# 16-head attention: the probabilities are divided by their sums on GpSimd before the transposes, not the head outputs after them

**Profile.** The page is one execution under the profiler, slowest core; times in us unless marked ns, Lnnn a source line. Parts: engine busy times, 40 slices in busy tenths (PEclk is TensorE's granted clock), DMA queues, the critical chain, the costliest instruction groups (busy, mean ns, idle before and its releaser), DMA issues. The chain is left out here.

```text
span 1937.9 us, 34883 instructions
## 1 busy us (share of the span) xinstructions
PE 1737.8 (90%) x11889; PEld 1414.0 (73%) x11889; DVE 1059.4 (55%) x2932; ACT 959.2 (49%) x2488; POOL 281.9 (15%) x248
## 2 busy tenths in 40 slices
PE   4999999848999999699985899999999489999997
PEld 3777778737888888569975677777776377888885
DVE  5666666544422321124434778888786366666654
ACT  3656555625222222122324777777776156655653
POOL 3111112021312211000001001110111411111100
PEclk9999999978999999899995999999998699999999
DMA  6545555433110110313226333434332355555552
GB/s 205 160 144 163 162 166 166 131 115 130 44 66 12 53 44 1 114 38 127 97 79 173 93 95 103 111 77 97 93 89 45 132 183 159 163 167 153 163 148 82
DMA packets 129183, 220.20 MB, mean 114 GB/s; under 512 B 12397, under 2 KB 47690, under 8 KB 129098
## 3 DMA queue, kind: packets, MB, share of 16 engines
q1 hardware_dynamic: 129098, 219.09, 37.7%
HBM read 153.96 MB, written 65.08 MB: 113 GB/s over the span
## 5 line engine op out<-in xcount | busy, mean ns | idle before, releaser
L505 ACT ACTIVATE l_Pb<-ps,l_negmax 128x256 f32<-128x256 f32 x512 | 235.6, 473 | 204.8 <-DVE l_negmax L630 204.8
L607 DVE COPY l_PTb<-ps 128x512 f32<-128x512 f32 x256 | 176.3, 689 | 274.1 <-PE ps L843 273.8
L843 PEld LDWEIGHTS ps<-ident,l_Pb 128*128 128x128 f32 x2048 | 223.1, 142 | 104.5 <-issue 90.6
L843 PE MATMUL ps<-ident,l_Pb 128*128 128x128 f32 x2048 | 283.3, 282 | 1.3 <-ACT l_PTb L490 1.3
L502 ACT ACTIVATE l_Pb<-l_Pb,l_negmax 128x256 f32<-128x256 f32 x512 | 218.5, 497 | 94.3 <-DVE l_negmax L625 93.8
L793 PE MATMUL ps<-l_xT,l_wq 128*128 128x256 f32 x1152 | 216.3, 309 | 20.1 <-DVE l_E L682 6.1
L793 PEld LDWEIGHTS ps<-l_xT,l_wq 128*128 128x128 f32 x1152 | 166.9, 198 | 33.6 <-DVE l_E L682 12.7
L625 DVE CUSTOM_DVE_ANT_0 l_Pb<-ps,l_maskN 128x256 f32<-128x256 f32 x512 | 187.1, 420 | 1.0 <-issue 0.9
L1158 PE MATMUL ps<-mlp_w,mlp_gT 128*128 128x512 f32 x768 | 185.8, 391 | 0.0
L1144 PE MATMUL ps<-mlp_xT,mlp_w 128*128 128x512 f32 x768 | 184.5, 392 | 1.4 <-DVE mlp_xT L1088 1.4
L490 ACT ACTIVATE l_PTb<-ps 128x512 f32<-128x512 f32 x256 | 151.5, 592 | 60.2 <-PE ps L843 58.1
(11 more groups left out here) (167 smaller groups left out, 2408.8 us busy)
## 6 DMA issues: line engine op xcount, KB each, us to landing
split<-l_E SPq DMA_DIRECT2D x64, 512.0 KB, 2.6
l_st<-split SPq DMA_DIRECT2D x128, 256.0 KB
l_cin<-in_ctx SPq DMA_DIRECT2D x32, 512.0 KB, 5.1
l_st<-split SPq DMA_DIRECT2D x128, 128.0 KB
hidden<-l_xo SPq DMA_DIRECT2D x24, 512.0 KB, 3.1
l_xin<-hidden SPq DMA_DIRECT2D x24, 512.0 KB, 4.1
l_xres<-hidden SPq DMA_DIRECT2D x24, 512.0 KB, 4.7
l_qst<-split SPq DMA_DIRECT2D x96, 128.0 KB
```

Of the source, the lines that this page charges most:

```text
L505: last = nc.scalar.activation(Pb[:, t, h], ps[:, B_A + t, (h % 2) * S:(h % 2 + 1) * S], ACT.Exp, bias=negmax[:, t, h:h + 1], accum_out=sum ...
L607: nc.vector.tensor_copy(PTb[:, sp_[1] % 2, 1, 2 * p:2 * p + 2, :], ps[:, B_PT + 1, :].rearrange("p (h s) -> p h s", h=2)).then_inc(sem["dv ...
L843: last = nc.tensor.transpose(ps[:, B_PT + kt, hh * S + t * P:hh * S + (t + 1) * P], Pb[:, t, 2 * p + hh, kt * P:(kt + 1) * P], ident[:])
```

**Old kernel.**

| | before |
|---|---|
| median of 3 runs | 1937.88 us (1937.35 to 1939.92) |
| profiled execution, its own time | 1939.85 us |
| span of the profile | 1937.9 us |
| TensorE busy | 1737.8 us (90%) |
| VectorE busy | 1059.4 us (55%) |
| ScalarE busy | 959.2 us (49%) |
| GpSimd busy | 281.9 us (15%) |
| TensorE busy from 200 to 300 us (layer 0), clock 1.00 | 96.49 us of 100 |
| TensorE busy from 1700 to 1800 us (layer 3), clock 1.00 | 97.97 us of 100 |
| transposes of the exponentials, L843, 128x128 | x2048, 283.3 us busy |
| copies of them by VectorE, L607 | x256, mean 689 ns |
| largest values by VectorE, L630 | x256, mean 681 ns |

**Reference program.**

```python
x = layer_norm(hidden_states, ln1_w, ln1_b)
q = (x @ q_w + q_b).reshape(B, LQ, H, HD).transpose(0, 2, 1, 3)
k = (encoder_hidden_states @ k_w + k_b).reshape(B, LK, H, HD).transpose(0, 2, 1, 3)
v = (encoder_hidden_states @ v_w + v_b).reshape(B, LK, H, HD).transpose(0, 2, 1, 3)
scores = jnp.einsum('bhqd,bhkd->bhqk', q, k) * scale
scores = jnp.where(mask, scores, mask_value)
attn = jax.nn.softmax(scores, axis=-1)
out = jnp.einsum('bhqk,bhkd->bhqd', attn, v)
out = out.transpose(0, 2, 1, 3).reshape(B, LQ, D)
out = out @ cproj_w + cproj_b
hidden = out + residual
...
```

**Change tried.** It acts in layers 0 and 3 (`NORM`). VectorE takes the reciprocals of the sums per pair, GpSimd multiplies the exponentials of the pair with them in place (128 partitions x 1024 numbers), and TensorE's transposes of the pair wait for that. The head outputs then go straight from PSUM into yT: ScalarE writes the high part, VectorE the low part. The transposes of OTs and of y, with their copies, divisions and splits, are gone. The output product is cut by yT's blocks k, and stands in the slots of steps 0 and 1; the first V product is spread over the slots of steps 2 and 3. VectorE takes the low part of Q and K ahead of its copy, and applies the layer norm at slot 1 of step 1; GpSimd's additions and multiplications of the norm and of the residual are placed around the scalings. The diff, with declarations left out:

```diff
@@ -156,6 +157,8 @@
     T_BANK = {("y", 0): 2, ("y", 1): 1, ("BT", 0): 2, ("O", 0): 1, ("BT", 1): 2, ("O", 1): 1, ("BT", 2): 2,
               ("V", 0): 1, ("x", 0): B_QK, ("x", 1): 2, ("V", 1): 1, ("BT", 3): B_QK, ("c", 0): 2, ("c", 1): 1}
+    if NORM:
+        T_BANK = {("O", 0): 1, ("O", 1): 2, ("V", 0): 1, ("x", 0): B_QK, ("x", 1): 2, ("V", 1): 1, ("c", 0): 2, ("c", 1): 1}
@@ -184,8 +187,8 @@
         Pb = al.sb("Pb", [P, TT, HS, S])
         PTb = al.sb("PTb", [P, 2, TT, HS, S])
-        OTs = al.sb("OTs", [P, BANK])
-        y = al.sb("y", [P, TT, D])
+        OTs = None if NORM else al.sb("OTs", [P, BANK])
+        y = None if NORM else al.sb("y", [P, TT, D])
         xres = al.sb("xres", [P, TT, D])
@@ -276,6 +280,17 @@
             b, gg = (vf, g - lag) if g >= lag else (vb, g - lag + STEPS)
             return None if b is None else (b, gg)
+        def scaled_step(vf, vb, g, p):
+            now, before = back_step(vf, vb, g, 2), back_step(vf, vb, g, 3)
+            if p:
+                return None if now is None else (*now, p - 1)
+            return None if before is None else (*before, NPAIR - 1)
+        def pair_no(b, g, p):
+            return b * (STEPS * NPAIR) + (g * NPAIR + p)
@@ -407,6 +423,47 @@
                     pool.wait_ge(sem["pool_g"], n * TT + (t + 1))
                     nc.gpsimd.tensor_tensor(norm[:, t], norm[:, t], rows["b"][:], ALU.add).then_inc(sem["pool_b"], 1)
+            def scale_pair(b, g, p):
+                pool.wait_ge(sem["dve_rc"], pair_no(b, g, p) + 1)
+                pair = Pb[:, :, 2 * p:2 * p + 2, :]
+                nc.gpsimd.tensor_tensor(pair, pair, rcpP[:, :, 2 * p:2 * p + 2].unsqueeze(3).broadcast_to([P, TT, 2, S]),
+                                        ALU.mult).then_inc(sem["p_scaled"], 1)
+            def norm_rstd(n):
+                pool.wait_ge(sem["dve_mv"], n * TT + TT)
+                nc.gpsimd.tensor_tensor(veps[:], mv[:, :, 1], eps[:], ALU.add).then_inc(sem["pool_ve"], 1)
+                pool.wait_ge(sem["pool_ve"], n + 1)
+                nc.gpsimd.tensor_tensor(rstd[:], veps[:], c["half"][:, 0:TT], ALU.pow).then_inc(sem["pool_rs"], 1)
+            def norm_gain(n, t):
+                pool.wait_ge(sem["dve_xn"], n * TT + (t + 1))
+                nc.gpsimd.tensor_tensor(norm[:, t], norm[:, t], rows["g"][:], ALU.mult).then_inc(sem["pool_g"], 1)
+            def norm_bias(n, t):
+                pool.wait_ge(sem["pool_g"], n * TT + (t + 1))
+                nc.gpsimd.tensor_tensor(norm[:, t], norm[:, t], rows["b"][:], ALU.add).then_inc(sem["pool_b"], 1)
+            def body_scaled(v, vf, vb, vo, u):
+                for g in range(STEPS):
+                    for p in range(NPAIR):
+                        if outp(v) and "ob" in rows and g == 0:
+                            if p == 0:
+                                pool.wait_ge(sem["xres_in"], vo * 16 + 16)
+                            nc.gpsimd.tensor_tensor(xres[:, p], xres[:, p], rows["ob"][:], ALU.add).then_inc(sem["pool_res"], 1)
+                        if nxt(v) and g == 2:
+                            norm_gain(vf + 1, p)
+                        sc = scaled_step(vf, vb, g, p)
+                        if sc is not None:
+                            scale_pair(*sc)
+                        if nxt(v) and (g, p) == (1, 0):
+                            norm_rstd(vf + 1)
+                        if nxt(v) and g == 2:
+                            norm_bias(vf + 1, p)
@@ -433,7 +490,7 @@
                         nc.gpsimd.tensor_tensor(xo[:, t], xo[:, t], rows["b"][:], ALU.add).then_inc(sem["pool_out"], 1)
-            bodies(pool, body)
+            bodies(pool, body_scaled if NORM else body)
@@ -480,9 +537,18 @@
                             act.wait_ge(sem["pe_pv"], (vb * STEPS + g) + 1)
-                            if g:
+                            if NORM:
+                                if O:
+                                    if g < KC - 1:
+                                        act.wait_ge(sem["pe_ok"], vo * (KC - 1) + (g + 1))
+                                    else:
+                                        act.wait_ge(sem["pe_T"], item_no(v, u, ("O", TT - 1)) + 1)
+                                nc.scalar.activation(yT[:, HI, g], ps[:, B_OT, 0:S], ACT.Copy).then_inc(sem["act_ot"], 1)
+                            elif g:
                                 act.wait_ge(sem["pe_T"], item_no(v, u, ("BT", g - 1)) + 1)
-                            nc.scalar.activation(OTs[:, 0:L["ot"]], ps[:, B_OT, 0:L["ot"]], ACT.Copy).then_inc(sem["act_ot"], 1)
+                            if not NORM:
+                                nc.scalar.activation(OTs[:, 0:L["ot"]], ps[:, B_OT, 0:L["ot"]], ACT.Copy).then_inc(sem["act_ot"], 1)
                         if sp_ is not None:
@@ -490,7 +556,7 @@
                                                  ps[:, B_PT, :].rearrange("p (h s) -> p h s", h=2),
                                                  ACT.Copy).then_inc(sem["act_pt"], 1)
-                        if O and g == 0 and p == 0:
+                        if O and g == 0 and p == 0 and not NORM:
                             high(v, u, "y", yT)
@@ -593,23 +659,36 @@
                     if has_ln and N and g == 1:
                         norm_stats(vf + 1)
-                    if has_ln and N and g == 2:
+                    if has_ln and N and g == 2 and not NORM:
                         dve.wait_ge(sem["pe_T"], ahead(v, u))
                         norm_apply(vf + 1)
                     sa = back_step(vf, vb, g, 2)
                     sp_ = back_step(vf, vb, g, 3)
                     for p in range(NPAIR):
+                        if NORM and F and p == NPAIR - 1:
+                            low_qk(vf, g)
                         if sp_ is not None:
                             n = unit(sp_[0], sp_[1], 2 * p + 1)
                             dve.wait_ge(sem["pe_pt"], n + 1)
                             nc.vector.tensor_copy(PTb[:, sp_[1] % 2, 1, 2 * p:2 * p + 2, :],
                                                   ps[:, B_PT + 1, :].rearrange("p (h s) -> p h s", h=2)).then_inc(sem["dve_pt"], 1)
-                        if F and p == NPAIR - 1:
+                        if not NORM and F and p == NPAIR - 1:
                             low_qk(vf, g)
-                        if O and g == 0 and p == 0:
+                        if NORM and B and p == NPAIR - 1:
+                            divide(v, u, vb, g)
+                        if O and g == 0 and p == 0 and not NORM:
                             low(v, u, "y", yT)
+                        sc = scaled_step(vf, vb, g, p) if NORM else None
+                        if sc is not None:
+                            reciprocals(*sc)
+                        if NORM and has_ln and N and (g, p) == (1, 1):
+                            dve.wait_ge(sem["pe_T"], ahead(v, u))
+                            norm_apply(vf + 1)
+                        if O and NORM and g == 2:
+                            add_output(v, u, vo, p)
                         if sa is not None:
@@ -630,11 +709,11 @@
                                                             ps[:, B_A + t, :].rearrange("p (h s) -> p h s", h=2),
                                                             AX_X, ALU.max, negate=True).then_inc(sem["dve_max"], 1)
-                    if O and g in (1, 2):
+                    if O and not NORM and g in (1, 2):
                         add_output(v, u, vo, g - 1)
                     if F and g == 3:
                         values(v, u, 0)
-                    if B and g < 3:
+                    if B and g < 3 and not NORM:
                         divide(v, u, vb, g)
@@ -645,7 +724,7 @@
                 if F:
                     values(v, u, 1)
-                if B:
+                if B and not NORM:
                     divide(v, u, vb, 3)
@@ -684,8 +763,19 @@
                     last.then_inc(sem["dve_e"], 1)
+            def reciprocals(b, g, p):
+                n = pair_no(b, g, p)
+                dve.wait_ge(sem["act_exp"], unit(b, g, 2 * p + 1) + 1)
+                wait(dve, sem["p_scaled"], n + 1 - NPAIR)
+                nc.vector.reciprocal(rcpP[:, :, 2 * p:2 * p + 2], sums[:, g, :, 2 * p:2 * p + 2]).then_inc(sem["dve_rc"], 1)
             def divide(v, u, vb, g):
+                if NORM:
+                    dve.wait_ge(sem["act_ot"], (vb * STEPS + g) + 1)
+                    nc.vector.tensor_tensor(yT[:, LO, g], ps[:, B_OT, 0:S], yT[:, HI, g], ALU.subtract).then_inc(sem["dve_yl"], 1)
+                    return
                 dve.wait_ge(sem["pe_T"], item_no(v, u, ("BT", g)) + 1)
@@ -753,6 +843,21 @@
             NM = len(PAIRS) * KC
+            O_SLOTS = [(0, 0), (0, 1), (1, 0), (1, 1)]
+            V_SLOTS = [(2, 0), (2, 1), (3, 0), (3, 1)]
+            def output_part(v, u, vo, k):
+                pe.wait_ge(sem["dve_yl"], vo * STEPS + (k + 1))
+                for t in range(TT):
+                    if k == 0:
```

(36 more changed lines are left out.)

**Predicted.** TensorE was taken to set the pace, with the scaling's latency not hidden: items +24 us, bias addition +8, drains some 5 back, given as +25 or so, so 1962 us, range 1928 to 1990.

**Effect.** The edit cost 0.89% of the run time.

The changed kernel takes 1957.61 us (median of 4 runs, 1954.81 to 1959.08), the kernel before 1938.90 us beside it: a ratio of 1.0089, 95% interval 1.0071 to 1.0106. It is slower by 18.7 us.

What follows compares the result with a forecast made beforehand.

Steps and rivals of the forecast that it cites:

- TensorE sets the pace: In the two 16-head stages TensorE is 96 to 98% busy in steady slices; a full step lasts 10.0 us.
- Sixteen transposes less save 2.2 us of an item: Per batch item TensorE loses eight transposes of head outputs and eight of y, about 2.2 us, 35 us over sixteen items.
- A multiplication of 128x1024 takes 2.55 us: GpSimd's scaling of each pair was priced at about 2.55 us from its 128x512 addition of 1280 ns.
- TensorE waits about half a microsecond for it in three of four steps: In 16-head items TensorE waits for pair 0's scaling in three of four steps; the fourth saves some 0.3 us.
- The chain from one batch of transposes over the Q and K copies, VectorE and GpSimd to the next: Pair 0's next transposes can start after about 10.5 us, against 10.0 before and 9.7 for TensorE alone.
- The item would lose 1.5 us net: Each batch item of both 16-head stages gets about 1.5 us longer, +24 us in all.
- The bias addition on GpSimd costs layer 0 another 1 us per item: In the first stage's first step a 1.28 us addition precedes a scaling: about +1 us per item, +8 us.
- The ends of the layers give back some 5 us: The drains of the 16-head stages get shorter, some 5 us in all.
- The forecast's own terms (24 and 8 more, 5 less): Over both stages: items +24 us, first-stage bias addition +8, drains some 5 back; sum given as +25 or so.
- The strongest other side: VectorE and GpSimd handovers overlap half a microsecond more, the chain fits under TensorE's 9.7 us: about 1910 us; faster 0.22.

**Why the prediction was right in sign and size, and which of its steps were not.**

The kernel became slower by 18.7 us (1938.90 to 1957.61); about 24 us had been forecast, to 1962. The main cause: GpSimd's multiplication of the exponentials, 1.90 us long, starts late and lies in the path, because VectorE takes the reciprocals behind the Q and K low part, a copy and a subtraction. With the reciprocals ahead of these and nothing else different the kernel takes 1916.50 us, 41 us less, and beats the kernel before by 1.1%. With the multiplication cut to a sixteenth, which leaves most of the probabilities undivided, it takes 1903.87 us: the time of the multiplication costs 54 us, and 41 of these go when it starts earlier.

- TensorE sets the pace where the change acts. Right for the kernel before (busy 96 us in 100 in layer 0's steady part). In the changed kernel it is busy for 90, and in the third of an item's four steps it no longer sets the pace.
- Sixteen transposes less save 2.2 us of an item. Nearly: with the short multiplication the item is 1.7 us shorter than before in layer 0 (43.77 against 45.45) and 1.6 in layer 3 (43.37 against 44.97). The other effects of the change, TensorE's wait of 1.4 us for the V bank above all, are in that figure too, so it is not the saving of the transposes alone.
- A multiplication of 128x1024 takes 2.55 us, twice the 128x512 addition. Wrong: 1.90 us, as long as 1.5 additions.
- TensorE waits about half a microsecond for it in three of four steps. This step failed. The chain from one batch of transposes over the Q and K copies, VectorE and GpSimd to the next was added up as 10.5 us; with 1.90 us in it, it is 9.9. The first two steps take 9.86 and 9.98 us, with no wait for GpSimd, against 9.76 and 9.78 with the short multiplication. The loss stands in the third step, 11.17 us against 8.66, and the wait of 1.10 us at its end is only its last part. With the norm put back where it stood the third step takes 9.81 us: there the chain is the limit, as forecast, but about the held VectorE the forecast said nothing.
- What was not foreseen: the layer norm's two VectorE instructions were moved right behind the reciprocal that releases a multiplication. Run beside it they took 2.55 us in place of 0.99 and delayed the largest values, the exponentials and the scores. With the norm alone put back where it stood the kernel took 1933.34 us, 24 us less, and the item fell from 46.57 to 45.02 us in layer 0 and from 45.69 to 44.18 in layer 3. Of the 27 us between the two profiles 21 stand in layers 0 and 3; 6 stand in the MLP and layers 1 and 2, which are the same in both kernels, so of the small gain over the kernel before (5.5 us) not all can be the change's.
- Also not foreseen: layer 0 starts 3.8 us later, since four weight instructions took 5.7 us in place of 2.5 beside GpSimd's part of the norm. The norm's place is not shown to be the cause: with the norm in the same place and the reciprocals earlier, the multiplication short, or the V product in one step, the four took 2.5 us, and GpSimd's instruction beside them 3.9 us in place of 1.28. Why the one or the other engine is held there is open.
- The item would lose 1.5 us net. It lost 1.12 in layer 0 and 0.72 in layer 3. The forecast was too high here by the length of the multiplication and too low by the held VectorE, and the two errors partly cancel: that the total came near is in part luck. The forecast's own terms (24 and 8 more, 5 less) add up to 27 us, not to the 25 that it used.
- The bias addition on GpSimd costs layer 0 another 1 us per item. Wrong: the slot it stands in takes 5.36 us in layer 0 and in layer 3, which has no such addition. The item of layer 0 lost 0.4 us more than that of layer 3, nearly all of it at the end of the third step, where TensorE waits 1.1 us for GpSimd in layer 0 and 0.7 in layer 3.
- The ends of the layers give back some 5 us. Right for the stretch behind the last transposes of layer 0 (5.2 us). But the start of the layer (3.8 us later) and its drain, the slots behind the last item (3.9 to 4.4 us, where most took 2.9 to 3.7), take more than that.
- The strongest other side, a chain under TensorE's 9.7 us and about 1910 us. It did not happen as written. With the reciprocals first it does: the first two steps take 9.77 us each, no wait for GpSimd is left in a steady item, and the kernel takes 1916.50 us.

The Trainium skill, "SBUF — State Buffer", section "Who interferes with whom", says that VectorE and GpSimd share a pair of SBUF ports under an exclusive lock, and that a VectorE tensor_scalar in a two-port mode, or a VectorE instruction with two SBUF inputs, contends with a GpSimd instruction that reads SBUF. The trace agrees: of the norm's two tensor_scalars the first, 0.17 us ahead of a multiplication, took 0.5 us and the second, 0.3 us behind its start, 2.12, while the multiplication took 2.11 in place of 1.90; the weights' instruction with two SBUF inputs took 1.49 us on the mean beside GpSimd's norm and 0.68 without; and the largest values, which read PSUM, took 0.68 us on the mean in both kernels. That the tensor_scalar runs in a two-port mode is inferred: a pair of them over 512 numbers takes 0.99 us, a pair of largest values over as many 1.29.

It was not tried how much of the remaining 12.6 us (1916.50 against 1903.87) is layer 0's residual addition ahead of the first multiplication and how much the long multiplication elsewhere, nor what the norm's old place and the early reciprocals give together.

**What to carry to other kernels.**

When a step of work moves to an idle engine, ask first when its input is ready and what stands in the queue ahead of the small instruction that releases it: here the place of a reciprocal of 0.17 us, ahead of or behind 2 us of other VectorE work, decided between 1.1% faster and 0.9% slower. Then look at which VectorE instructions that read SBUF will run beside the new GpSimd work, and give them a place where VectorE is idle anyway. A busy share of 27% on GpSimd says nothing on either.

**What the runs showed of the hardware that was not expected.**

- GpSimd multiplied 128x1024 by a factor repeated over 256 numbers in 1.90 us, where 128x512 plus a full row took 1.28 us: 1.86 against 2.50 ns per number and partition.
- A pair of VectorE instructions of 0.54 us each took 2.55 us beside a GpSimd instruction that started 0.17 us after the first of them: the second took 2.12 us, and the GpSimd instruction 2.11 in place of 1.90. VectorE's reads of PSUM (copies of 689 ns and largest values of 681 ns before, 689 and 679 after) did not lengthen on the mean.
- The order of the recorded starts does not tell which engine is held. GpSimd's instruction started 0.29 us ahead of four VectorE instructions with two SBUF inputs in four kernels: in one VectorE took 5.71 us for them and GpSimd 1.50, in the other three VectorE took 2.49 and GpSimd 3.91 or 3.92.
